# A sandwich of global attention and six local-attention layers: the inverse norms computed by one GpSimd power instead of VectorE's Newton steps

## The diff under test

VectorE keeps the floor under the sums and the addition of EPS, and hands on with a new semaphore. GpSimd, at the end of its own step, raises the 66 numbers to the power of minus a half with one elementwise instruction, whose exponents lie in a constant tile. The next step of GpSimd begins after it.

```diff
+        minus_half = sb("minus_half", [P, NUN * UH + TT])
...
+            nc.gpsimd.memset(minus_half[:], -0.5)
...
         @block.gpsimd
+            def roots(n, F, C):
+
+                lo, hi = 0 if F else NORMS, NORMS + TT if C else NORMS
+                pool.wait_ge(sums_ready, n + 1)
+                need_apart(pool, scaled, n * NUN if F else LAST * NUN)
+                nc.gpsimd.tensor_tensor(nrm[:, 2, lo:hi], nrm[:, 0, lo:hi], minus_half[:, lo:hi], ALU.pow).then_inc(root_ready, 1)
+                wait_apart(pool, cleared, root_ready, n + 1)
...
                     add_turned(n, 6)
                     add_turned(n, 7)
+                if F or C:
+                    roots(n, F, C)
...
         @block.vector
             def sum_squares(n, u):
+                if u == 0:
+                    need(dve, root_ready, n)
...
             def roots(n, t, F, C):
                 lo, hi = 0 if F else NORMS, NORMS + TT if C else NORMS
-                v, s, y = (nrm[:, i, lo:hi] for i in range(3))
                 if F:
                     dve.wait_ge(norm_done, (n + 1) * (NUN // 2))
-                    need(dve, scaled, n * NUN)
                     last = nc.vector.tensor_scalar(nrm[:, 0, 0:NORMS], nrm[:, 0, 0:NORMS], NORM_FLOOR, None, ALU.max)
                 if C:
                     dve.wait_ge(var_ready, t + 1)
                     last = nc.vector.tensor_scalar(nrm[:, 0, NORMS:NORMS + TT], tb[:, 0, 0:TT], EPS, None, ALU.add)
-                step_v.then_wait(last)
-                rsqrt(nc, step_v, v, s, y, root_ready)
-                wait_apart(dve, cleared, root_ready, n + 1)
+                last.then_inc(sums_ready, 1)
```

More of the change, by code:

```diff
@@ L702, in build_layers @@
             sem("xs_ready"), sem("raw_ready"), sem("squared"), sem("turned"), sem("added"), sem("norm_done"))
-        root_ready, scaled, tq_ready, tq_copied = sem("root_ready"), sem("qk_scaled"), sem("qkT_ready"), sem("qkT_copied")
+        sums_ready, root_ready, scaled, tq_ready, tq_copied = sem("sums_ready"), sem("root_ready"), sem("qk_scaled"), sem("qkT_ready"), sem("qkT_copied")
         residual = sem("residual_added")
@@ L717, in build_layers @@
         NORMS = NUN * UH
-        V_BODY = 1 + RSQRT_STEPS - 1
+        V_BODY = 0
         CONSTS, FFN_PARTS, WPARTS, VMOVES = 3, 3, 6, 3
@@ L1239, in step @@
                     roots(n, t, F, C)
-                assert step_a.here == (A_BODY if A else 0) and step_v.here == (V_BODY if F or C else 0)
+                assert step_a.here == (A_BODY if A else 0) and step_v.here == 0
                 assert step_e.here == (E_BODY if E else 0)
```

## What the kernel has to compute

```python
def l2norm(t):
    return t / jnp.maximum(jnp.linalg.norm(t, axis=-1, keepdims=True), 1e-12)

def attn_layer(x, Wqkv, qs, ksc, Wo):           # 16 heads of 64, windows of 32
    q, k, v = jnp.split(x @ Wqkv, 3, -1)
    ...
    q = l2norm(q) * qs
    k = l2norm(k) * ksc
    ...                                          # rotary turn of q and k, with scales
    out = local_attention(q, k, v)
    return out @ Wo

def ffn_layer(x, g, bln, W1, b1, W2, b2):
    mu = x.mean(-1, keepdims=True)
    var = ((x - mu) ** 2).mean(-1, keepdims=True)
    xn = (x - mu) / jnp.sqrt(var + 1e-05) * g + bln
    a, gate = jnp.split(xn @ W1 + b1, 2, -1)
    return a * jax.nn.gelu(gate, approximate=False) @ W2 + b2

for i in range(6):
    x = attn_layer(shift_tokens(x), ...) + x
    x = ffn_layer(shift_tokens(x), ...) + x
x = x + _layernorm(x_layers)
```

## The kernel as it stood

| | us | share of the span |
|---|---|---|
| time, median of two runs | 2160.61 | |
| span of the profiled execution | 2171.9 | |
| PE, TensorE matmul, busy | 1951.5 | 90% |
| PEld, TensorE weight load, busy | 1554.2 | 72% |
| DVE, VectorE, busy | 1750.8 | 81% |
| ACT, ScalarE, busy | 1325.0 | 61% |
| POOL, GpSimd, busy | 1109.8 | 51% |

### One profiled run, no edit

One profiled execution on the slowest core, in us unless ns is written; L12 is line 12 of the kernel. 1 busy time (PEld: TensorE's weight loads), 2 busy tenths in 40 slices (PEclk: granted clock), 3 DMA queues, 4 the chain that ended last, 5 costly groups with the idle time before them and its releaser, 6 DMA issues. The chain is left out here.

```text
span 2171.9 us, 84137 instructions
## 1 busy us (share of the span) xinstructions
PE 1951.5 (90%) x33353; PEld 1554.2 (72%) x33353; DVE 1750.8 (81%) x3241; ACT 1325.0 (61%) x2485; POOL 1109.8 (51%) x1423
## 2 busy tenths in 40 slices
PE   4888881699999999999999999999999999999993
PEld 3555551477787888878888788888788887888872
DVE  6898864687888888888888888888888888888864
ACT  3676651356666666666666766676756666666651
POOL 3000000765566655666565756566756566565630
PEclk8688755799999999999999999999999999999997
DMA  2000000210010201102010111010201010110100
GB/s 65 13 19 28 30 20 17 84 31 24 17 34 19 83 21 32 33 19 73 28 34 17 34 56 45 17 34 17 73 28 34 21 31 23 50 34 17 34 19 20
DMA packets 27859, 72.24 MB, mean 33 GB/s; under 512 B 7139, under 2 KB 12686, under 8 KB 27022
## 3 DMA queue, kind: packets, MB, share of 16 engines
q1 hardware_dynamic: 25726, 70.29, 10.8%
q10 hardware_dynamic: 2064, 1.05, 0.2%
HBM read 21.22 MB, written 5.37 MB: 12 GB/s over the span
## 5 line engine op out<-in xcount | busy, mean ns | idle before, releaser
L1118 DVE TENSOR_TENSOR cs<-rawb,rots 128x1024 f32<-128x1024 f32 x384 | 464.1, 1219 | 117.6 <-ACT sq L930 112.6
L866 POOL TENSOR_TENSOR part<-cs 128x256 f32<-128x256 f32 x384 | 280.9, 732 | 450.9 <-DVE cs L1118 450.1
L875 POOL TENSOR_TENSOR part<-part,nrm 128x512 f32<-128x512 f32 x384 | 394.0, 1052 | 67.5 <-DVE nrm L102 67.5
L930 ACT ACTIVATE sq<-rawb 128x512 f32<-128x512 f32 x384 | 228.9, 596 | 199.7 <-PE rawb L1283 192.8
L867 POOL TENSOR_TENSOR part<-cs 128x256 f32<-128x256 f32 x384 | 280.7, 731 | 0.0
L1307 PE MATMUL wide<-idf,part 128*128 128x128 f32 x1536 | 226.5, 275 | 5.0 <-ACT kT L939 2.5
L1281 PE MATMUL rawb<-wh,xh 128*128 128x512 f32 x384 | 186.6, 486 | 48.5 <-POOL xl L850 29.8
L951 ACT ACTIVATE pr<-pr 128x512 f32<-128x512 f32 x192 | 121.2, 631 | 176.2 <-DVE pr L1144 176.1
L1122 DVE TENSOR_REDUCE nrm<-sq 128x16 f32<-128x1024 f32 x192 | 228.1, 1209 | 0.0
L1341 PEld LDWEIGHTS wide<-V,pT 64*32 64x32 f32 x12288 | 187.4, 106 | 55.6 <-issue 55.5
L1341 PE MATMUL wide<-V,pT 64*32 64x65 f32 x12288 | 215.1, 218 | 8.8 <-issue 4.2
(11 more groups left out here) (208 smaller groups left out, 4027.8 us busy)
## 6 DMA issues: line engine op xcount, KB each, us to landing
V<-V SPq DMA_DIRECT2D x96, 390.0 KB, 4.0
stage<-w_qkv_dram SPq DMA_DIRECT2D x6, 1536.0 KB, 8.7
V<-V SPq DMA_DIRECT2D x48, 130.0 KB, 3.5
scratch<-g_osb SPq DMA_DIRECT2D x8, 512.0 KB, 2.6
wo<-w_o_dram SPq DMA_DIRECT2D x6, 512.0 KB, 9.2
w<-w_dram SPq DMA_DIRECT2D x6, 384.0 KB, 3.0
w<-w_dram SPq DMA_DIRECT2D x6, 192.0 KB, 2.9
g_oc<-scratch SPq DMA_DIRECT2D x32, 32.0 KB
```

Source lines behind the costliest of these rows:

```text
L866: nc.gpsimd.tensor_tensor(dst[:, :, 0, :], c[:, :, 0, :], s[:, :, 1, :], ALU.add)
L875: nc.gpsimd.tensor_tensor(p3, p3, nrm[:, 2, UH * u:UH * u + UH].unsqueeze(2).to_broadcast([P, UH, HD]), ALU.mult).then_inc(scaled, 1)
L930: nc.scalar.activation(sq[:, u % RING, :], rawb[:, u % 2, :], ACT.Square).then_inc(squared, 1)
L1118: nc.vector.tensor_tensor(dst, src, tab, ALU.mult).then_inc(turned, 1)
```

## A guess before measuring

TensorE was taken to set the pace, so GpSimd's power ahead of the split (1.5 us, less about 0.15) delays each projection: 47 x 1.35 = 63 us added, for 2224 us, between 2172 and 2320.

## On the chip

The edit cost 30.2% of the run time.

The changed kernel takes 2820.97 us (median of two runs, 2811.85 and 2830.10) against 2160.61: a ratio of 1.3015, 95% interval 1.2955 to 1.3075. The forecast was 2224 us, in a range up to 2320. Of seven later runs of the kernel before, median 2166.69 us, one took 2500.56 us at a granted clock of 0.723 (the other six: 0.935 to 0.946), and the ratios under the experiments leave it out; they are not exactly the quotients of the printed medians.

The account below looks back on a forecast made before the run.

Parts of the forecast that it names:

- the length X of the power: GpSimd's power ahead of the split: estimated 1.5 us, bounds 0.6 (2182 us) and 3.5 (2318 us); each step loses X less about 0.15.
- the gap behind the root: On GpSimd, from the power's end to the split's start: about 0.1 us, the power from about 1019.5, split ending near 1021.96 + X.
- The forecast's way to a faster kernel: Power no dearer than a plain operation, split no later, part of the 0.53 us wait goes: at most 25 us, 2136 us.
- pacemaker: Inside the layers TensorE sets the pace, busy 34.68 of 35.30 us a step; a delay ahead of a matmul lengthens the step.
- its last wait at the border: Between two steps TensorE waits 0.53 us for GpSimd's split of the next inputs, not for the roots, before the projection.
- the norms themselves would give nothing back: Norms start near 1022.1 + X instead of 1023.46, but TensorE reaches their transposes only after the projection: no gain.
- The work taken from VectorE: The 4 us taken from VectorE lie in its idle time, as its next rotation waits for the same projection.
- The forecast's own sum: At the border of steps, X less about 0.15 for each of 47 later splits: 47 x 1.35 = 63 us.

## Looking back

### Why the prediction was wrong

The forecast was 2224 us, between 2172 and 2320; the kernel takes 2820.97 us, 1.30 times the 2160.61 of before. The direction was right, and the size was far outside the range.

**The main cause.** One elementwise power on GpSimd over 128 x 66 numbers takes 10.94 us, and it stands once in every step on the path to TensorE's next matmul. With a product in its place, and all else of the change kept, the kernel took 2206.14 us, 1.0165 times the kernel before. With the power over 34 of the 66 numbers it took 2571.96 us, and the power 5.83 us. TensorE's wait for the split that stands behind the power on GpSimd grew from 29.8 to 564.0 us in all.

**The step that failed: the length X of the power, "my estimate is five times a plain operation, X = 1.5 us", with 3.5 us as its bound.** It measured 10.94 us. A product of that size was measured at 0.33 us, as guessed (0.3), but the power is 33 times that. The rows of the kernel before held only the plain operations, and no factor to a power followed from them; neither did the upper bound. The Trainium skill ("GPSIMD Engine Reference", section 3.1, "Elementwise — side-by-side cycle accounting") gives about 2.6 cycles an element for a plain operation of two inputs. The plain operations here agree: 0.45 us for 128 numbers of a partition and 0.73 for 256 are, as an estimate at the 1.2 GHz of the same page (section 1, "Specifications"), 2.6 cycles for each further number. At that clock the power's 0.16 us is, as an estimate, 192 cycles for each number; no run here shows what GpSimd does in them.

**A term that was missing: TensorE's clock.** The sum let the step grow by the wait alone. After 12.17 us without work the granted clock was 0.51, 1.2 GHz, and the same matmuls from the projection to the first transpose took 6.01 us in one step and 4.91 in the next, against 3.19 before. With TensorE kept busy through the wait by transposes that nothing reads, that stretch took 3.19 us again and the kernel 2715.60 us: some 105 us of the 660, give or take 10, are the clock.

**A term that was too small: the gap behind the root.** The sum had 0.1 us between the end of the root and the start of the split. It is 0.98 us behind the power, and 0.98 us behind the product as well, so it does not come from the power, and it is part of the 40 us that the kernel with the product loses. With the power moved behind the split, the gap between it and the instruction that follows was 0.32 us. The first instruction of the split waits for several semaphores, with counts held in registers; which of them takes the time was not tried. The forecast's way to a faster kernel, 2136 us if the power cost no more than a plain operation, missed this gap too: with the product, at 0.33 us, the kernel took 2206.14 us.

**What held.** TensorE was named as the pacemaker (34.68 of 35.30 us busy), and its last wait at the border as the one for the split. In the steps followed that wait went from 0.62 to 12.17 us, 11.55 more, beside the power's 10.94. It was also said that the norms themselves would give nothing back. Seen from the projection they even came earlier: they are applied from 1344.04, 0.25 us before the projection at 1344.29, where before the change they came 0.98 us behind it (1023.46 and 1022.48). TensorE reached their transposes only after the projection. The work taken from VectorE, 170 us in all, gave nothing back either, as was said: its next rotation waits for that projection, and with the product in place of the power, and the same work taken from VectorE, the kernel was no faster than before.

**The sum with the measured terms.** In the pair of neighbouring steps followed, the border costs 11.4 us more, the stretch at the lower clock 2.3 and the rest about 0.5, together 14.2; over all 47 steps the mean is 13.6 us, 639 us of span. The first steps of the layer part lose less (the first three 12.0, 8.1 and 11.8 us), and so do those at the change of a layer (11.9 to 13.2); they were not followed one by one. The forecast's own sum comes to the same: with 10.94 us for the power it gives 47 x 10.79 = 507 us, the longer gap adds 47 x 0.88 = 41, and the clock 47 x 2.3 = 108: 656 of the 660.

**Was it the order?** With the power moved behind the split, the wait for the split returned to 0.56 us and a wait of 8.89 us for the norms took its place; the kernel took 2676.45 us. So the order explains about 145 us. The rest remained in either place at this border. The lower clock is in it too: the four transposes behind that wait took 1.11 us against 0.60.

### What to carry to other kernels

An operation that no row of the trace prices should be forecast with a range that reaches as far as ignorance does, or be timed once by itself before it is put on a path; the price of a sum or a product said nothing of the power here. Before work is moved off a busy engine, ask what stands behind it in the order of the engine that takes it: here 10.94 us went ahead of the split that feeds the engine that sets the pace, to save VectorE 3.9 us that it spent beside TensorE's work. A long wait of TensorE had a second price here, 2.3 us a step, the lower clock of the matmuls behind it, and cheap matmuls that nothing reads can show how large that is.

### What the runs showed of the hardware

- GpSimd's elementwise power took 0.70 us for 2 numbers a partition, 5.83 for 34, 10.57 for 64 and 10.94 for 66; a product of 66 took 0.33 us.
- TensorE's granted clock after pauses, in these kernels: behind 1.48 us the matmuls of 512 columns ran as before, 0.23 us apart. Behind 6.90, 8.89 and 12.17 us they ran at the lower level, 0.42 to 0.43 us apart for 512 columns. The clock came back at different times from step to step: granted 0.51 and 0.63 over the same 15 matmul records, which took 6.01 and 4.91 us. The steps alternate between 50.1 and 48.9 us, a difference of about the same size.
- With 104 transposes of 128x128 that nothing reads (11.52 us) put into that wait of 12.17 us, the granted clock stayed at 1.00, and the kernel took about 105 us less.
- On GpSimd the first instruction of the split, which waits for several semaphores with counts in registers, started 0.98 us after the end of the instruction before it, whether that was a power of 10.94 us or a product of 0.33 us.
